# Attention pipeline on eight cores: where the softmax inputs, the keys and queries, the outputs and the tile sums stand among the steps

### What does this kernel compute?

```python
sc = jnp.einsum('bhsd,bhnd->bhsn', q, kc) * scale            # queries with the mean key of each block of 4
pc = msoftmax(sc, cmask[None, None])
oc = jnp.einsum('bhsn,bhnd->bhsd', pc, vc)
top_idx = jax.lax.top_k(jnp.where(not_own, pc, -1.0), 1)[1]  # one other block, beside the token's own
sf = jnp.einsum('bhsd,bhskd->bhsk', q, sk) * scale           # own and selected block, 8 keys
of = jnp.einsum('bhsk,bhskd->bhsd', msoftmax(sf, fmask), sv)
sw = jnp.einsum('bhsd,bhsjd->bhsj', q, kw) * scale           # window: the token and the one before it
ow = jnp.einsum('bhsj,bhsjd->bhsd', msoftmax(sw, (wpos >= 0)[None, None]), vw)
o = g[..., 0:1] * oc + g[..., 1:2] * of + g[..., 2:3] * ow   # g = sigmoid(x @ Wg)
x = x + o.transpose(0, 2, 1, 3).reshape(b, s, H * DH) @ Wo   # x was normed ahead of the projections
```

### What does the change do?

The inputs of the softmax are made in two parts. `window_inputs` (window scores, the own block's mean score, the window maximum and differences, the gates' inputs) is called on its own: in step 5 of an even period for that period, and in step 0 of the next period for an odd one. `softmax_inputs` keeps the rest and is called in step 2 in both kinds of period. GpSimd no longer waits for the softmax inputs ahead of the fourth local product in odd periods. In even periods the pieces `k`, `q0`, `q1` go from steps 2, 3, 4 to 0, 0, 1, `t4` from 7 to 8, the outputs from steps 0, 0, 1 to 2, 2, 4, and the tile sums start a step later; in odd ones the local sums start a step later and `k`, `q1` and most of `t0` to `t7` stand a step later. The normed rows are written four tiles in step 3 and four in step 4, where no feed-forward layer follows.

```diff
@@ -551,10 +551,10 @@
 
         SOURCES = {"r": ROUTED[0:2], "y": ["o0", "o1"], "U0": ["F0"], "U1": ["F1"], "Y": ["U0", "U1"], "k": NORMED}
         START, TAIL = -1, GIS
-        STEPS = {"o0": 0, "o1": 0, "y": 1, "n0": 10, "n1": 10, "r": 11}
+        STEPS = {"o0": 2, "o1": 2, "y": 4, "n0": 10, "n1": 10, "r": 11}
         STEPS_BEFORE_H = {"o0": -1, "o1": -1, "y": 0, "F0": 3, "F1": 3, "U0": 4, "U1": 4, "Y": 5}
-        STEPS_SAME_H = {"k": 2, "q0": 3, "q1": 4, "t0": 5, "t1": 6, "t2": 6, "t3": 7, "t4": 7, "t5": 8, "t6": 9, "t7": 10}
-        STEPS_NEXT_H = {"h0": 4, "h1": 4, "k": 5, "q0": 6, "q1": 6, "t0": 7, "t1": 7, "t2": 8, "t3": 8, "t4": 9, "t5": 9, "t6": 10, "t7": 10}
+        STEPS_SAME_H = {"k": 0, "q0": 0, "q1": 1, "t0": 5, "t1": 6, "t2": 6, "t3": 7, "t4": 8, "t5": 8, "t6": 9, "t7": 10}
+        STEPS_NEXT_H = {"h0": 4, "h1": 4, "k": 6, "q0": 6, "q1": 7, "t0": 7, "t1": 8, "t2": 8, "t3": 9, "t4": 9, "t5": 10, "t6": 10, "t7": 11}
         STEPS_AFTER_FFN = {"h0": 8, "h1": 8, "k": 9, "q0": 9, "q1": 10, "t0": 10, "t1": 10, "t2": 11, "t3": 11, "t4": 11, "t5": 12, "t6": 12, "t7": 12}
 
         CENTRED_AT, NORMED_H_AT, FFN_NORMED_H_AT = STEPS_BEFORE_H["y"] + 1, 3, 8
@@ -643,9 +643,10 @@
             return head, UNIT_TILES[u], 1 if u == 0 else 2
 
 
-        LOCAL_SUMS = [{1: [0], 2: [1], 3: [2], 4: [3, 4]}, {1: [0], 2: [1], 3: [2], 4: [3], 5: [4]}]
-        SUMS = [{5: [0], 6: [1], 7: [2, 3], 8: [4], 9: [5, 6], 10: [7]}, {6: [0], 7: [1], 8: [2], 9: [3], 10: [4, 5], 11: [6, 7]}]
-        SOFTMAX_AT = [2, 3]
+        LOCAL_SUMS = [{1: [0], 2: [1], 3: [2], 4: [3, 4]}, {2: [0], 3: [1], 4: [2, 3], 5: [4]}]
+        SUMS = [{6: [0], 7: [1, 2], 8: [3, 4], 9: [5], 10: [6, 7]}, {6: [0], 7: [1], 8: [2], 9: [3], 10: [4, 5], 11: [6, 7]}]
+        SOFTMAX_AT = 2
+        WINDOWS_AT = 5
 
         def weigh_tile(eng, gi, g, j):
 
@@ -785,8 +786,6 @@
                                 attention_deviation(out // GROUPS + BATCH)
                         if i >= 2:
                             pool.wait_ge(m["local_ready"], gi * (BLK + 1) + i - 1)
-                        if i == BLK - 1 and g:
-                            pool.wait_ge(m["ex_in"], gi)
                         if i < BLK:
                             q = queries[:, :, i, :].unsqueeze(2).to_broadcast([P, HALVES, i + 1, GD])
                             k = keys[:, :, 0:i + 1, :]
@@ -917,22 +916,27 @@
                             act.wait_ge(free, p.n + 2)
                             act.sem_inc(m["tok_copied"], TILES)
 
-                def normed_rows(n, ready):
+                def normed_rows(n, ready, tiles):
 
                     act.wait_ge(m["rstd_ready"], n)
                     act.wait_ge(m["gained"], n)
-                    for j in range(TILES):
+                    for j in tiles:
                         last = nc.scalar.activation(h[:, j, :], ln.xg[:, j, :], ACT.Identity, scale=ln.rstd[:, j:j + 1])
-                    last.then_inc(m[ready], 1)
+                    if tiles[-1] == TILES - 1:
+                        last.then_inc(m[ready], 1)
 
                 def norm_ends(gi, k):
 
                     out = gi - GROUPS
                     it = out // GROUPS + BATCH
                     if k == NORMED_H_AT and has_ffn(out):
-                        normed_rows(norms_until(it) - (it < ITS), "f_normed")
-                    if k == (FFN_NORMED_H_AT if has_ffn(out) else NORMED_H_AT) and it < ITS:
-                        normed_rows(norms_until(it), "h_ready")
+                        normed_rows(norms_until(it) - (it < ITS), "f_normed", range(TILES))
+                    if it < ITS:
+                        if has_ffn(out):
+                            if k == FFN_NORMED_H_AT:
+                                normed_rows(norms_until(it), "h_ready", range(TILES))
+                        elif k in (NORMED_H_AT, NORMED_H_AT + 1):
+                            normed_rows(norms_until(it), "h_ready", range(BLK) if k == NORMED_H_AT else range(BLK, TILES))
 
                 def keep_selected(gi, g, k, part):
 
@@ -1000,7 +1004,7 @@
                         pick_first(*two)
                     if three:
                         keep_selected(*three, 1)
-                    if k == SOFTMAX_AT[gi % GROUPS] + 1 and gi:
+                    if k == SOFTMAX_AT + 1 and gi:
                         softmax_exps(gi - 1, (gi - 1) % GROUPS)
                     if k < UNITS:
                         below_max(gi, gi % GROUPS, k)
@@ -1371,33 +1375,40 @@
                 PICKS_AT, ROUTE_AT = UNITS, UNITS + 2
 
                 NORM_AT, NORMED_AT = [7, 8, 8], 9
-                SM_FIRST, SM_SECOND, SM_STEPS = 3, 6, 7
-
-                def softmax_inputs(gi, g):
+                SM_WINDOWS, SM_FIRST, SM_SECOND, SM_STEPS = 3, 5, 8, 9
+
+                def window_inputs(gi, g):
 
                     chain = Chain(dve, m["c_step"], gi * SM_STEPS)
                     f, w, c = f_sc[g], w_sc[g], c_sc[g]
-                    ef, ew, ec = exf[g], exw[g], exc[g]
-                    dve.wait_ge(m["k_sel_ready"], gi * UNITS + UNITS + 2)
                     dve.wait_ge(m["local_ready"], gi * (BLK + 1) + BLK + 1)
-                    dve.wait_ge(m["cmp_copied"], gi * UNITS + UNITS + 1)
-                    v.memset(f[0:1, 0:BLK, :, BLK:], NEG)
                     v.memset(w[0:1, 0, 0, :], NEG)
-                    flat = lambda t: t.rearrange("p j h -> p (j h)")
-                    v.memset(c[0:1, 0, 0:BLK, :], NEG)
                     v.tensor_copy(by_r(w[:, 1]), diagonal(f, 0, 0, BLK))
                     v.tensor_copy(by_r(w[:, 0])[:, :, 1:, :], diagonal(f, -1, 1, BLK - 1))
                     own = by_r(c[:, 1])[:, :, BLK - 1, :]
                     chain(v.tensor_reduce(own, f[:].rearrange("p (f r) h c -> p f r h c", f=HALVES)[:, :, BLK - 1, :, 0:BLK], X_AXIS, ALU.add))
                     chain(v.tensor_scalar(own, own, 1.0 / BLK, None, ALU.mult))
+                    flat = lambda t: t.rearrange("p j h -> p (j h)")
+                    chain(tt(mx[:, 2, :], flat(w[:, 0]), flat(w[:, 1]), ALU.max))
+                    tt(exw[g], w[:].rearrange("p a j h -> p a (j h)"), mx[:, 2, :].unsqueeze(1).to_broadcast([P, 2, NW]), ALU.subtract)
+                    v.tensor_scalar(g_in[:], tok_vg[gi % 3][:, :, GD:], -80.0, None, ALU.max).then_inc(m["gate_in_ready"], 1)
+                    chain.finish(SM_WINDOWS)
+
+                def softmax_inputs(gi, g):
+
+                    chain = Chain(dve, m["c_step"], gi * SM_STEPS, SM_WINDOWS)
+                    f, c = f_sc[g], c_sc[g]
+                    dve.wait_ge(m["k_sel_ready"], gi * UNITS + UNITS + 2)
+                    dve.wait_ge(m["cmp_copied"], gi * UNITS + UNITS + 1)
+                    v.memset(f[0:1, 0:BLK, :, BLK:], NEG)
+                    chain(v.memset(c[0:1, 0, 0:BLK, :], NEG))
+                    rows = lambda t: t[:].rearrange("p j h c -> p (j h) c")
+                    flat = lambda t: t.rearrange("p j h -> p (j h)")
                     v.scalar_tensor_tensor(out=mx[:, 0, :], in0=flat(c[:, 0]), scalar=FLOOR, in1=flat(c[:, 1]), op0=ALU.max, op1=ALU.max)
-                    v.tensor_reduce(mx[:, 1, :], f[:].rearrange("p j h c -> p (j h) c"), X_AXIS, ALU.max)
-                    chain(tt(mx[:, 2, :], flat(w[:, 0]), flat(w[:, 1]), ALU.max))
-                    v.tensor_scalar(g_in[:], tok_vg[gi % 3][:, :, GD:], -80.0, None, ALU.max).then_inc(m["gate_in_ready"], 1)
-                    two = lambda k: mx[:, k, :].unsqueeze(1).to_broadcast([P, 2, NW])
-                    tt(ef[:].rearrange("p j h c -> p (j h) c"), f[:].rearrange("p j h c -> p (j h) c"), spread(mx[:, 1, :], 2 * BLK), ALU.subtract)
-                    tt(ew, w[:].rearrange("p a j h -> p a (j h)"), two(2), ALU.subtract)
-                    tt(ec, c[:].rearrange("p a j h -> p a (j h)"), two(0), ALU.subtract).then_inc(m["ex_in"], 1)
+                    chain(v.tensor_reduce(mx[:, 1, :], rows(f), X_AXIS, ALU.max))
+                    tt(exf[g].rearrange("p j h c -> p (j h) c"), rows(f), spread(mx[:, 1, :], 2 * BLK), ALU.subtract)
+                    tt(exc[g], c[:].rearrange("p a j h -> p a (j h)"), mx[:, 0, :].unsqueeze(1).to_broadcast([P, 2, NW]),
+                       ALU.subtract).then_inc(m["ex_in"], 1)
                     chain.finish(SM_FIRST)
 
                 def softmax_sums(gi, g):
@@ -1451,10 +1462,9 @@
                     for p in at_step(gi, k - 1):
                         if normed(p):
                             centre(st.x[image_of(p.gi)][:], [1])
-                    softmax_at = SOFTMAX_AT[gi % GROUPS]
                     if k == 1 - gi % GROUPS:
                         low_keys(gi, gi % GROUPS)
-                    if gi and k == softmax_at + 2:
+                    if gi and k == SOFTMAX_AT + 2:
                         softmax_weights(before)
                     for i in LOCAL_SUMS[gi % GROUPS].get(k, []):
                         local_sum(gi, gi % GROUPS, i)
@@ -1472,10 +1482,16 @@
```

(10 more changed lines are left out.)

### What does the profiler show before the change?

The page is one execution under the profiler, slowest core; times in us unless marked ns, Lnnn a source line. Parts: engine busy times, 40 slices in busy tenths (PEclk is TensorE's granted clock), DMA queues, the critical chain, the costliest instruction groups (busy, mean ns, idle before and its releaser), DMA issues. The chain is left out here.

```text
span 1111.3 us, 20511 instructions; the slowest of 8 cores (1103.7 to 1111.3 us)
## 1 busy us (share of the span) xinstructions
PE 957.3 (86%) x6780; PEld 820.8 (74%) x6780; DVE 836.1 (75%) x1612; ACT 776.3 (70%) x2154; POOL 577.9 (52%) x734
## 2 busy tenths in 40 slices
PE   5478898989998999887998889898989899888698
PEld 4267798878887888776888778788878888745443
DVE  4445878887888788876988588879877888986554
ACT  3347776978697869777887669787868786753343
POOL 2240555756574757574665366574756575671000
PEclk9668988998899899989998689889988998988799
DMA  3133132303130314004310423041304121000000
GB/s 89 26 79 74 32 71 55 87 19 73 34 91 15 91 35 97 10 8 95 75 35 1 96 61 77 6 100 32 77 5 109 39 70 42 10 20 1 5 6 9
DMA packets 39481, 54.38 MB, mean 49 GB/s; under 512 B 11280, under 2 KB 29136, under 8 KB 39248
## 3 DMA queue, kind: packets, MB, share of 16 engines
q1 hardware_dynamic: 39216, 52.78, 20.1%
q10 hardware_dynamic: 160, 0.30, 0.1%
HBM read 5.85 MB, written 1.05 MB: 6 GB/s over the span
## 5 line engine op out<-in xcount | busy, mean ns | idle before, releaser
L1201 PE MATMUL bank<-kv_part,pick 128*128 128x256 f32 x1536 | 273.4, 317 | 21.7 <-DVE k_selected L1360 20.9
L1201 PEld LDWEIGHTS bank<-kv_part,pick 128*128 128x128 f32 x1536 | 224.2, 205 | 36.5 <-issue 26.9
L1180 PEld LDWEIGHTS bank<-v_block_mean,prob_t 128*128 128x128 f32 x1536 | 203.4, 205 | 21.8 <-issue 20.6
L1180 PE MATMUL bank<-v_block_mean,prob_t 128*128 128x34 f32 x1536 | 206.5, 282 | 14.6 <-ACT prob_t L972 11.9
L437 POOL TENSOR_TENSOR v_prod<-v_sel,exps 128x512 f32<-128x512 f32 x128 | 135.1, 1055 | 85.4 <-DVE o_tok L1441 82.1
L864 ACT ACTIVATE v_sel<-bank 128x256 f32<-128x256 f32 x256 | 111.4, 435 | 77.9 <-PE bank L1201 76.2
L1341 DVE TENSOR_REDUCE c_scores<-bank 128x2 f32<-128x512 f32 (+1 forms) x192 | 131.9, 687 | 40.3 <-PE bank L1142 35.7
L1360 DVE TENSOR_TENSOR k_selected<-bank,tok_queries 128x256 f32<-128x256 f32 x256 | 105.4, 419 | 73.4 <-ACT v_sel L864 72.9
L1441 DVE TENSOR_REDUCE o_tok<-v_prod 128x128 f32<-128x896 f32 (+1 forms) x120 | 139.3, 1178 | 8.1 <-POOL v_prod L435 7.4
L957 ACT ACTIVATE below_max<-bank,c_scores 128x256 f32<-128x256 f32 x256 | 110.7, 501 | 46.5 <-DVE c_scores L1341 45.3
L797 POOL TENSOR_TENSOR v_prod<-tok_queries,tok_keys 128x256 f32<-128x256 f32 (+1 forms) x64 | 100.8, 1588 | 68.2 <-DVE exps L1400 42.7
(11 more groups left out here) (267 smaller groups left out, 1917.3 us busy)
## 6 DMA issues: line engine op xcount, KB each, us to landing
q_stack<-q_parts SPq DMA_DIRECT2D x256, 128.0 KB, 2.3
k_stack<-k_part SPq DMA_DIRECT2D x256, 32.0 KB, 1.9
prev_keys<-tok_keys SPq DMA_DIRECT2D x32, 63.5 KB
prev_values<-tok_values_gates SPq DMA_DIRECT2D x32, 63.5 KB
w_in<-attn_w SPq DMA_DIRECT2D x4, 396.0 KB, 3.6
q_parts<-moe_w SPq DMA_DIRECT2D x1, 1024.0 KB, 5.3
conv_w_raw<-conv_w SPq DMA_DIRECT2D x2, 288.0 KB, 4.4
tokens_dram<-tokens SPq DMA_DIRECT2D x2, 256.0 KB, 2.0
```

The lines of the kernel that those rows point to most:

```text
L1180: last = mm(PV[:, i * VW:(i + 1) * VW], prob_t[k % 2][:, tile_cols(f * len(tiles) + i)], vc[g][:, f, head, :], start=f == 0, stop=f == nk - 1)
L1201: last = mm(GA[n % 2][:, t * 2 * GD:(t + 1) * 2 * GD], pick[k % 2][:, tile_cols(f * len(tiles) + j - tiles[0])], cols, start=f == 0 and a ...
```

### How long did it take before?

| | |
|---|---|
| time, median of 3 runs | 1113.33 us (1112.79 to 1121.16) |
| the profiled execution's own time | 1113.02 us |
| its span on the slowest core | 1111.3 us (cores 1103.7 to 1111.3) |
| granted TensorE clock, mean by core | 0.904 to 0.911 |
| TensorE matmul busy | 957.3 us, 86% |
| VectorE busy | 836.1 us, 75% |
| ScalarE busy | 776.3 us, 70% |
| GpSimd busy | 577.9 us, 52% |

### What happened to the run time?

The edit cost 1.0% of the run time.

The kernel became slower: 1124.62 us median of 20 runs (1117.32 to 1131.59) against 1113.72 us before (20 runs), ratio 1.010, 95% interval 1.0078 to 1.0122. The profiled execution has a span of 1122.7 us on its slowest core, 1109.8 us on its fastest.

A forecast was written before the change was run, and what follows sets the result against it. TensorE was taken to set the attention's pace, held up once a period by VectorE's softmax. Gathers' waits of 20.9 us plus 13 us of clock falls made a 34 us ceiling; half, 17 us, gave 1096 us, range 1078 to 1115.

The forecast's parts named there:

- Softmax block shorter, so TensorE's stall goes: Attention, even periods: VectorE's shorter softmax stretch holds TensorE up less; ceiling 34 us, half of it, 17 us, taken.
- 20.9 us of waits of the gathers: Whole run: TensorE's gathers wait this long for the selected products, 3.4 us at worst; counted as gain in the ceiling.
- eight clock falls of 1.6 us: Eight even periods: each was assumed to lose a TensorE clock fall like the one seen, 13 us together.
- The fall of 1.6 us: Even period at 523 us: TensorE's granted clock falls to 0.59 for 4 us behind the softmax, costing 1.6 us.
- The block was to shrink: VectorE's softmax inputs in an even period were estimated to shrink from 3.5 to about 1.3 us.
- The copy of 1.62 us: One small VectorE copy within the softmax inputs, 522.5 to 526.1 us, which the change moves out of this stretch.
- Keys and queries go ahead of the block, so everything comes earlier: Even periods: keys and queries precede the softmax inputs, so scores and selected products come earlier; no separate size.
- Odd periods counted as nothing: Odd periods also have a clock fall, to 0.50, but feed-forward work loads the same steps; gain counted as 0.
- The fall that the prediction read, at 591 us: Odd period: TensorE's granted clock falls to 0.50; no gain counted from it.
- GpSimd's hold counted as nothing: GpSimd's 42.7 us of waiting for the softmax inputs goes, but GpSimd has slack; gain counted as nothing.
- The way to a slower kernel: Early keys and queries await stack transfers, ScalarE stands still: 2 us in 8 periods, about 1129 us; chance 0.10.

### Why the prediction missed

The kernel was forecast to become faster, 1096 us, and became slower, 1124.6 us against 1113.7.

**The main cause.** The projections of keys and queries in even periods were put into steps 0, 0 and 1. With nothing but these three pieces one step later (1, 1, 2) the kernel takes 1107.3 us, and with them in their old steps 2, 3, 4 it takes 1107.5: their early place costs 17 us, and the rest of the change gains 6 us on the kernel before. The same three numbers put into the kernel before make it 1138.6 us, 25 us slower.

**How the place costs time.** ScalarE may write the key part only when the 32 transfers of the period before, which read it, have landed. In the even period that begins at 274 us the sync engine issues them over 20.1 us, and the last leaves 3.9 us after the period has begun. So ScalarE stood still 50.1 us in eight waits in the whole run, with all its other work of that step behind it in its queue, and TensorE, whose next projection needs the same PSUM bank, lost 30.0 us behind that. Step 0 of an ordinary even period (one that is not behind a feed-forward layer) takes 8.3 us, with TensorE idle for 2.9 of them, where it takes 6.0 with 0.8 idle when the pieces stand in steps 1, 1, 2. The period as a whole takes 53.0 us instead of 50.9. The longest of the waits, 13.9 us in the first period, shows no loss against the kernel before: that period took 56.5 us before and 55.9 after.

But the length of the wait does not tell the loss. The runs side by side (ScalarE's wait for the transfers in the whole run on the slowest core; then length, TensorE's idle time and the time at the lower clock in an ordinary even period, the mean of periods 2, 4, 6, 12 and 14 on eight cores; all in us):

| keys and queries of even periods | ScalarE's wait | period | TensorE idle | clock low | kernel |
|---|---|---|---|---|---|
| kernel before, steps 2, 3, 4 | 4.5 | 50.7 | 3.9 | 5.0 | 1113.7 |
| kernel before, steps 0, 0, 1 | 22.7 | 54.3 | 4.7 | 10.9 | 1138.6 |
| changed kernel, steps 0, 0, 1 | 50.1 | 53.0 | 5.2 | 8.3 | 1124.6 |
| changed, `k` in 0, queries in 3, 4 | 52.1 | 51.6 | 4.9 | 6.4 | 1116.0 |
| changed, 0, 0, 1, transfers one step earlier | 29.8 | 54.7 | 5.2 | 11.8 | 1127.7 |
| changed, steps 1, 1, 2 | 16.2 | 50.9 | 5.3 | 2.7 | 1107.3 |
| changed, steps 2, 3, 4 | 4.2 | 51.3 | 5.0 | 4.3 | 1107.5 |

With `k` alone in step 0 and the queries late, ScalarE waited as long as in the changed kernel and TensorE stood still as long, only at another instruction; yet this takes 1116.0 us. So `k` in step 0 costs 8.7 us (1116.0 less 1107.3) and the two queries with it another 8.6 us (1124.6 less 1116.0). In the kernel before, the early pieces made the ordinary even periods 3.6 us longer although ScalarE does not wait for a transfer in any of them.

**What the clock adds.** The granted clock was at 0.50, its lower level of 1.2 GHz, for 152 us of the attention in the changed kernel and for 120 us with the old steps (mean of eight cores); TensorE was idle 103 and 98 us. Taking half the low-clock time as lost, an estimate, the two differences make 16 + 5 = 21 us, where the attention differs by 17 (906.1 and 889.2 us). For the kernel before and the same with the early pieces (147 and 176 us low, 100 and 109 us idle) they make 15 + 9 = 24 us, where it differs by 23. By this estimate most of the price was paid at a lower clock, behind the idle time, and not as a wait.

**Softmax block shorter, so TensorE's stall goes (the gain of 17 us).** Wrong in size and place. The prediction counted on 20.9 us of waits of the gathers in the whole run and eight clock falls of 1.6 us. The gathers' waits are 25.1 us after the change, in 26 short pieces instead of 10 long ones, and 19.0 us even with the pieces in their old steps. The fall of 1.6 us was read in an even period behind a feed-forward layer; in the five ordinary ones the clock was low for 1.7 us in steps 3 to 5, behind the softmax, of which half, 0.8 us, is lost by the same estimate. With the pieces in their old steps TensorE's idle time at step 3 did go, from 1.9 us to none, but 3.7 us of it came up in steps 0 to 2, where there had been none, and the period took 51.3 us against 50.7 before. The block was to shrink from 3.5 to 1.3 us; in the even period at 274 us it took 2.6, and the part that moved to step 0 another 3.3.

The copy of 1.62 us was read as the price of a small copy that could be moved away. The traces have it as the price of being the next operation beside a product of GpSimd: in odd periods of the kernel before, where GpSimd was held back, the same copy took 0.16 us. Moved, it takes 0.43 us, and the operation that took its place went from 0.19 to 1.53 us and ended with GpSimd's product. The Trainium skill has this in "SBUF — State Buffer", section "SBUF: two separate sides": VectorE and GpSimd share a port pair as an exclusive lock, for VectorE when its instruction has two SBUF inputs or runs in a two-port mode, so that the later one waits for the whole of the other's instruction. This trace agrees, with the 0.19 and 1.53 us for an operation of two SBUF inputs.

**Keys and queries go ahead of the block, so everything comes earlier.** This is the step that failed. It was argued from VectorE's queue alone; what the pieces write, and who still reads it, was named only as a way to a slower kernel and put at nothing in the sum. Measured, this step alone costs 17 us, and ScalarE waits 50.1 us for the readers.

**Odd periods counted as nothing.** Also wrong. The odd periods without feed-forward work shrank by 3.1 us each (periods 1, 3, 5, 11 and 13: 287.4 to 271.9 us in all, mean of eight cores) and paid for the 6 us that the rest of the change gains. Their clock was low for 9.0 us each before and 4.1 after, which by the same estimate makes 2.4 of the 3.1 us. The fall that the prediction read, at 591 us, lies in one of the three odd periods with a feed-forward layer. It was not the removal of GpSimd's hold that gained the time (with the hold put back the five take 272.2 us), nor the later step of `k` and `q1` in odd periods (267.7 us with both put back), nor the early keys and queries of even ones (285.7 us with them alone in the kernel before). Which of the other moves did it (among them the window inputs, the softmax in step 2, the local sums and every second of `t0` to `t7`) was not tried. The three with a feed-forward layer (7, 9 and the last) grew, by 5.6 us in all; why is open.

**GpSimd's hold counted as nothing.** Right as to the time: with the hold put back the changed kernel takes 1123.6 us. The 42.7 us of waiting went, but at the same products GpSimd's waits for VectorE's local scores rose from 51.5 to 102.7 us.

**The way to a slower kernel.** The prediction named it: keys and queries in steps 0 and 1 wait for the transfers of the period before. It gave it 2 us a period, 1129 us, and a chance of one in ten. Behind the first period the wait was 4.2 to 5.3 us in six even periods and 7.9 in one. That 16 us in all stand near the 17 measured is chance, as the wait and the loss do not go together. The numbers that give the wait's size stood in the trace of before: there the last transfer was issued 0.1 to 1.9 us ahead of an ordinary even period and 8.7 to 10.9 us into one behind a feed-forward layer, a transfer takes 2.3 us to land, and the change itself put the last queries of odd periods, which start the transfers, a step later.

**What stays open.** The wait is not the whole price of the place. With the transfers one step earlier TensorE idled 2.2 us at step 3 of an ordinary even period, and the clock was low for 11.8 us of it. With the pieces in steps 1, 1, 2 TensorE is idle just as long in such a period (5.2 and 5.3 us), 2.3 us of it in step 2, and the clock is low for only 2.7 us. No run separates what makes one idle stretch dearer than the other.

### What carries over to other kernels?

Before a piece of work is moved ahead, list every buffer that it overwrites and find in the trace when the last reader is through, the transfers' landing included; a buffer that a queue of 32 transfers reads stays taken for more than 20 us after the first is issued. One step can be all the difference: here 1124.6 against 1107.3 us. A wait that is new in the profile is not yet the loss: here most of it went from the ordinary periods without a gain, as TensorE's idle time moved to a later step and the clock stayed low for longer. And an operation that looks dear beside another engine's work may owe its time to the neighbour: look at the same operation where that engine is quiet before counting on moving it.

### What did the runs show of the hardware?

The clock can stay at its lower level while TensorE is busy without a break: with the transfers one step earlier it was 0.51, 0.50 and 0.50 in three windows of 4 us in which TensorE was busy 4.00 us each. The Trainium skill, "TensorE: Matmul & The Clock Gate", section "What's actually happening", says that the ratio follows how busy the array has been recently. The fall behind the idle 2.2 us agrees; the length of the stay is not explained by TensorE's busy time in these rows.

The eight cores run the same program, and still their spans differ. They lay 7.6 us apart before (1103.7 to 1111.3 us) and 12.9 us apart after (1109.8 to 1122.7 us) in the profiled executions, and 16.1 us in the mean of 20 runs of the changed kernel, against 8.4 us in 15 runs of the kernel before. The spread does not follow the clock alone: with the pieces in their old steps the clock was low for less time than before (120 against 147 us), and the spans lay 13.9 us apart (1089.7 to 1103.6 us). As the metric takes the slowest core, part of the loss is this spread: the attention became 8.3 us longer in the mean of the cores, the kernel 10.9 us.
